# A gated cross-attention block with three PSUM banks for the scores, one for the FFN, and a rewritten order of its start

## Chip, cores and metric

The kernel runs on one core of a Trainium2 chip. The metric is the device time of one execution in microseconds; lower is better. Times come in sets of runs and stand as median with the lowest and highest.

## The reference

x is 32 x 64 x 512, ctx is 32 x 64 x 128, all in float32. The two gates and the scale are single numbers.

```python
def _L0_xattn_ref(pcd_up, pcd_down, Wq, Wk, Wv, Wskip):
    q = jnp.einsum('oc,bcn->bon', Wq, pcd_up)
    k = jnp.einsum('oc,bcm->bom', Wk, pcd_down)
    v = jnp.einsum('oc,bcm->bom', Wv, pcd_down)
    energy = jnp.einsum('bcn,bcm->bnm', q, k) / scale
    attention = jax.nn.softmax(energy, axis=-1)
    x = jnp.einsum('bnm,bcm->bcn', attention, v)
    return jnp.einsum('oc,bcn->bon', Wskip, pcd_up) + x
...
x = x + jnp.tanh(g_xattn[0]) * _L0_xattn_ref(_layernorm(x, axis=-1), ctx_1024, ...)
x = x + jnp.tanh(g_ffn[0]) * _L0_ffn_ref(_layernorm(x, axis=-1), kernel, scale)
```

The FFN is a product with a 512 x 512 matrix of +1 and -1, times the scale.

## The kernel before

The 32 batches go in 16 pairs; a pair's 2 x 64 channels fill the 128 partitions. The weights of queries and keys are multiplied once (`w_products`), so the keys come out of one matmul with that product (`make_keys`, in five groups of pairs) and x needs no query projection. `make_values` does the same for the values in four groups. Both go from PSUM to SBUF by copies on VectorE (`copy_keys`, `copy_values`).

For each pair t the steps are, with the engine that does them:

- VectorE: `measure_x` and `statistics` (mean and variance of x(t)), GpSimd: `rstd_of`, VectorE: `normalize`.
- TensorE: `scores`, eight matmuls, four for each of the two batches b = 0, 1 into that batch's bank.
- VectorE: `maxima(t, b)`, ScalarE: `exponentials(t, b)` with their sums, VectorE: `invert(t, b)`, GpSimd: `divide(t, b)`.
- TensorE: `turn_probs(t, b)`, ScalarE: `copy_probs(t, b)`, TensorE: `skip(t)` (the skip product, which begins the sum in `ps_attn[t % 2]`) and `values(t)` (which ends it), VectorE: `residual(t)`, which gives x1.
- VectorE: `measure_x1` and `statistics(t + 4)`, GpSimd: `rstd_of(t + 4)` and `normalize_x1`, ScalarE: `head` (the f16 head of x1), GpSimd: `rest` (its f16 remainder), SyncE: `turn`, two transposing DMAs, TensorE: `ffn(t)`, VectorE: `result(t)`, SyncE: `store(t)`.

Nothing schedules this at run time. The order of every engine's queue is the order in which the code issues the calls, and semaphores tie the queues together. From pair 4 on there is a loop over t on each engine; pairs 0 to 3 are written out by hand, since the keys and values of later pairs are made among them. In the loop TensorE does `scores(t)`, `values(t-2)`, `ffn(t-4)`, `turn_probs(t-1)`, `skip(t)`. An engine takes its queue in order, so an instruction that waits holds up all behind it.

The eight PSUM banks are two for scores, two for turned probabilities, two `ps_attn` and two `ps_ffn`. At the start the FFN's banks also take the values (`ps_ffn[0]`) and the keys (`ps_ffn[1]`). With one bank per batch, scores(t) has to wait until both exponentials of pair t-1 have read theirs:

```python
pe.wait_ge(exp_ready, 2 * t)
```

The gates are loaded by three DMAs of GpSimd's queue, each spread over 128 partitions. `keep_warm` issues matmuls on zeros while TensorE has nothing else to do.

Of the kernel before, what the change touches and what calls it, by code (L numbers as in the profile page):

```python
# [11 lines left out]
P = 128  # L12
# [3 lines left out]
def flamingo_gated_block(nc, x, ctx, g_xattn, g_ffn, Wq, Wk, Wv, Wskip, signs, scale, out):  # L16
# [18 lines left out]
    with ExitStack() as stack:  # L35
# [16 lines left out]
        gates = sbuf("gates", [P, 4])  # L52
# [40 lines left out]
        ps_values, ps_keys = ps_ffn  # L93
        late_turned = {LAST - 1 + b: ps_probs_t[b][:, :].rearrange("p (k m) -> p k m", k=NT) for b in range(2)}
        setup_banks = [ps_attn[0][:, 0:P], ps_probs_t[0][:, 0:C], ps_probs_t[1][:, 0:C]]
        last_halves = [(slice(0, N // 2), ps_ffn[1]), (slice(N // 2, N), ps_attn[0])]
# [5 lines left out]
        gates_loaded = sem("gates_loaded")  # L102
        signs_loaded = sem("signs_loaded")
# [47 lines left out]

        def measured(g):
            return slice(0 if g < PAIRS else 1, 2 if g >= AHEAD else 1)

        @block.sync
        def _(sp):
# [23 lines left out]
            load_ctx(0)  # L180
            sp.wait_ge(score_w_loaded, 32)
            load_x(1)
# [27 lines left out]
        def _(pe):  # L210
            def keep_warm(count):
                for _ in range(count):
                    pe.matmul(ps_ffn[0][:, 0:P], zeros[:, :], zeros[:, :], start=True, stop=True)

            def make_keys(k):
# [12 lines left out]
            def make_values(k):  # L228
# [4 lines left out]
                else:  # L233
                    pe.wait_ge(vals_ready, k)
                for i, t in enumerate(range(first, end)):
                    mm = pe.matmul(ps_values[:, i * P:(i + 1) * P], ctx_in[:, t, :], value_w[:, :], start=True, stop=True)
                mm.then_inc(vals_made, 1)

            def scores(t):
# [3 lines left out]
                else:  # L243
                    pe.wait_ge(keys_ready, t // 4 + 1)

                    pe.wait_ge(exp_ready, 2 * t)
                for j in range(NT):
                    for b, half in enumerate(halves):
                        mm = pe.matmul(ps_scores[b][:, j, :], up[half, t, j * P:(j + 1) * P], keys[half, t, :],  # L249
# [42 lines left out]
            def ffn(t, parts=(0, 1)):  # L292
                if 0 in parts:
# [3 lines left out]
                    elif t == 1:  # L297
                        pe.wait_ge(keys_ready, len(KEY_GROUPS) - 1)
                    else:
                        pe.wait_ge(out_ready, t - 1)  # L300
                for part in parts:
                    ffn_part(t, part, ps_ffn[t % 2])
# [13 lines left out]
            keep_warm(10)  # L316
# [4 lines left out]
            keep_warm(3)  # L321
            make_keys(0)
            keep_warm(2)
            scores(0)
# [365 lines left out]
```

## Time and profile before

| | us |
|---|---|
| median of 3 runs (lowest to highest) | 118.79 (118.54 to 118.85) |
| the profiled execution, its whole time | 118.33 |
| its span in the profile | 116.4 |
| TensorE busy in the span | 107.0 (92%) |
| VectorE busy | 89.7 (77%) |
| ScalarE busy | 72.5 (62%) |
| GpSimd busy | 80.6 (69%) |
| GpSimd per pair in the loop: rstd 0.69, x_normed 0.77 to 1.03, two divides of 1.04, flat_lo 1.16 | 4.7 to 5.0 |

The span is what the profiler sees between the first and the last instruction; some 2 us of the whole time lie around it. The granted clock of TensorE was at its upper level in all slices of the page. The busy time of TensorE is a modelled one and lies near its share of the span, so it says little on whether an instruction could have come sooner; for that one reads in the timeline when the same step recurs. The profile has the score matmuls at line L249, the maxima at L491, the reciprocals at L496, the exponentials at L386, normalize at L486, the copies of the values at L458, the divides at L620 and x_normed at L629.

### The profile page before, as it was taken

How to read it: one execution, taken by the hardware profiler on the slowest of the kernel's cores; microseconds unless marked ns; L12 is line 12 of the kernel's file. 1: busy time of each engine (PE TensorE's matmuls, PEld its weight loads, DVE VectorE, ACT ScalarE, POOL GpSimd, SP SyncE). 2: the span in 40 equal slices, each digit the busy share in tenths (PEclk: the TensorE clock that was granted, in tenths of full speed). 3: DMA queues.
4: the chain of work that ended last, by engine and by line, in shares of the span. 5: the costliest groups of instructions: out<-in, count | busy, mean ns of one | idle time of the engine just before them, and what ended most of it. 6: DMA issues, size and time to landing. Idle time of an engine off the chain costs nothing. (4 is left out here: it accounts for less than half of the span.)

```text
span 116.4 us, 2313 instructions
## 1 busy us (share of the span) xinstructions
PE 107.0 (92%) x702; PEld 62.1 (53%) x702; DVE 89.7 (77%) x236; ACT 72.5 (62%) x307; POOL 80.6 (69%) x94
## 2 busy tenths in 40 slices
PE   6896997969999999999999999999999999999980
PEld 6784482734746463646464645454545555633550
DVE  2349988987998879797969696969696968657960
ACT  0414557396859494949494949494949498951200
POOL 6401598359696969696969697979787899884100
PEclk9999999999999999999999999999999999999999
DMA  3255656610404545454648554542423343442243
GB/s 95 52 158 156 195 171 227 201 52 0 90 0 90 181 95 180 90 180 90 183 67 192 109 180 89 181 92 97 81 99 76 104 79 110 90 135 45 90 166 107
DMA packets 23180, 13.61 MB, mean 117 GB/s; under 512 B 16384, under 2 KB 19200, under 8 KB 23168
## 3 DMA queue, kind: packets, MB, share of 16 engines
q1 hardware_dynamic: 22624, 13.38, 42.4%
q10 hardware_dynamic: 448, 0.10, 0.4%
q8 instruction: 5, 0.08, 0.4%
q14 instruction: 7, 0.06, 0.2%
q0 software_dynamic: 96, 0.00, 0.1%
HBM read 5.60 MB, written 4.19 MB: 84 GB/s over the span
## 5 line engine op out<-in xcount | busy, mean ns | idle before, releaser
L386 ACT ACTIVATE probs<-ps_scores,minus_max 128x128 f32<-128x128 f32 x128 | 44.8, 375 | 5.3 <-DVE minus_max L491 5.3
L620 POOL TENSOR_TENSOR probs<-probs,inv_sums 128x512 f32<-128x512 f32 x32 | 33.6, 1050 | 9.6 <-DVE inv_sums L496 9.5
L386 ACT ACTIVATION_READ_ACCUMULATOR probs<-ps_scores,minus_max 128x1 f32 x128 | 27.7, 216 | 0.0
L249 PEld LDWEIGHTS ps_scores<-keys,up 64*128 64x128 f32 x256 | 15.9, 187 | 14.8 <-issue 14.0
L615 POOL TENSOR_TENSOR rstd<-var_eps,minus_half 128x2 f32<-128x2 f32 (+1 forms) x20 | 12.7, 636 | 15.2 <-DVE var_eps L481 15.2
L491 DVE TENSOR_REDUCE minus_max<-ps_scores 128x4 f32<-128x512 f32 x32 | 20.6, 682 | 2.0 <-PE ps_scores L249 1.9
L249 PE MATMUL ps_scores<-keys,up 64*128 64x128 f32 x256 | 18.6, 283 | 2.7 <-ACT probs L386 2.5
L401 ACT ACTIVATE flat_hi<-x_normed 128x512 f16<-128x512 f32 x14 | 8.8, 630 | 18.4 <-POOL x_normed L629 18.4
L394 ACT ACTIVATE probs_t<-ps_probs_t 128x512 f32<-128x512 f32 x32 | 18.2, 631 | 3.2 <-PE ps_probs_t L266 3.2
L275 PE MATMUL ps_attn<-probs_t,vals 128*64 128x512 f32 x64 | 17.3, 617 | 0.5 <-ACT probs_t L394 0.5
L266 PEld LDWEIGHTS ps_probs_t<-ident,probs 128*128 128x128 f32 x128 | 14.9, 141 | 5.0 <-POOL probs L620 1.4
L266 PE MATMUL ps_probs_t<-ident,probs 128*128 128x128 f32 x128 | 16.9, 273 | 0.1
L258 PE MATMUL ps_attn<-up,skip_w 128*128 128x512 f32 x32 | 16.5, 597 | 0.1
L637 POOL TENSOR_TENSOR flat_lo<-x_normed,flat_hi 128x512 f16<-128x512 f32 x14 | 16.2, 1157 | 0.0
L287 PE MATMUL ps_ffn<-signs_sb,turned_hi 128*128 128x512 f16 (+1 forms) x64 | 16.1, 374 | 0.0
L287 PE MATMUL ps_ffn<-signs_sb,turned_lo 128*128 128x512 f16 (+1 forms) x64 | 16.0, 373 | 0.0
L629 POOL TENSOR_SCALAR x_normed<-x,minus_mean,rstd 128x512 f32<-128x512 f32 x15 | 14.2, 945 | 1.6
L496 DVE RECIPROCAL inv_sums<-sums 128x4 f32<-128x4 f32 x32 | 5.6, 174 | 10.3 <-ACT probs L386 10.3
L463 DVE BATCH_NORM_STATS2 moments<-x_all 128x6 f32<-128x512 f32 x16 | 10.9, 679 | 3.0 <-DMA x_all<-in_x 3.0
L500 DVE TENSOR_TENSOR x<-ps_attn,x_all 128x512 f32<-128x512 f32 x16 | 10.9, 678 | 2.3 <-PE ps_attn L275 2.3
L287 PEld LDWEIGHTS ps_ffn<-signs_sb,turned_hi 128*128 128x128 f16 x64 | 5.3, 97 | 13.6 <-issue 9.7
L505 DVE SCALAR_TENSOR_TENSOR x_all<-ps_ffn,ffn_gain,x 128x512 f32<-128x512 f32 x15 | 10.9, 725 | 0.4 <-PE ps_ffn L287 0.4
(56 smaller groups left out, 94.8 us busy)
## 6 DMA issues: line engine op xcount, KB each, us to landing
x_all<-in_x SPq DMA_DIRECT2D x16, 256.0 KB, 2.9
out<-x_all SPq DMA_DIRECT2D x15, 256.0 KB, 2.2
ctx_in<-in_ctx SPq DMA_DIRECT2D x1, 512.0 KB, 3.6
ctx_in<-in_ctx SPq DMA_DIRECT2D x1, 256.0 KB, 3.0
signs_raw<-in_L_ffn_kernel SPq DMA_DIRECT2D x1, 256.0 KB, 2.9
out<-x_all SPq DMA_DIRECT2D x2, 128.0 KB, 1.9
turned_hi<-flat_hi SPq DMA_TRANSPOSE x14, 2.4
turned_lo<-flat_lo SPq DMA_TRANSPOSE x14, 2.4
```

The source lines that it names most:

```text
L249: mm = pe.matmul(ps_scores[b][:, j, :], up[half, t, j * P:(j + 1) * P], keys[half, t, :], start=True, stop=True)
L258: pe.matmul(ps_attn[t % 2][:, :], skip_w[:, :], up[:, t, :], start=True, stop=False, skip_group_check=True)
L266: mm = pe.transpose(ps_probs_t[b][:, j * P:(j + 1) * P], probs[:, t % 2, b, j, :], ident[:, :])
L275: mm = pe.matmul(ps_attn[t % 2][half, :], vals[:, t, half], probs_t[:, t % 2, b, :], start=False, stop=True, skip_group_check=True)
L287: mm = pe.matmul(sums_to[:, cols], turned[:, t % 2, k, :], signs_sb[:, k, cols], start=part == 0 and k == 0, stop=part == 1 and k == NT - 1)
L386: last = nc.scalar.activation(probs[:, t % 2, b, j, :], ps_scores[b][:, j, :], ACT.Exp, bias=minus_max[:, t, b, j:j + 1], accum_out=sums[: ...
L394: nc.scalar.activation(probs_t[:, t % 2, b, :], ps_probs_t[b][:, :], ACT.Copy).then_inc(probs_t_ready[b], 1)
L491: nc.vector.tensor_reduce(minus_max[:, t, b, :], ps_scores[b][:, :, :], AX_X, ALU.max, negate=True).then_inc(max_ready, 1)
L615: nc.gpsimd.tensor_tensor(rstd[:, g, cols], var_eps[:, g, cols], minus_half[:, cols], ALU.pow).then_inc(rstd_ready, 1)
L620: nc.gpsimd.tensor_tensor(probs[:, t % 2, b, :, :], probs[:, t % 2, b, :, :], inv_sums[:, t, b, :, None].broadcast_to([P, NT, M]), ALU.mul ...
L629: nc.gpsimd.tensor_scalar(x1_normed[:, t % 2, :], x1[:, t, :], minus_mean[:, t + AHEAD, 1:2], rstd[:, t + AHEAD, 1:2], ALU.add, ALU.mult). ...
L637: nc.gpsimd.tensor_tensor(flat_lo[:, t % 2, :], x1_normed[:, t % 2, :], flat_hi[:, t % 2, :], ALU.subtract).then_inc(lo_ready, 1)
```

## The change

**Banks.** The scores take three banks in turn: batch b of pair t uses bank (2t + b) mod 3, and scores(t) waits for the first half of the exponentials of pair t-1 only. The FFN has one bank, so `ffn(t)` waits for result(t-1); the last FFNs use scores banks that are free by then. Values of groups 0 and 1 now go through `ps_attn[1]`, those of groups 2 and 3 and all keys through the one `ps_ffn`, which adds waits between them.

**Start.** The gates are loaded by SyncE onto one partition and spread by a matmul with a row of ones. x(1) is loaded before the wait for the score weights. TensorE turns the value and skip weights before scores(0), and scores(1) comes before skip(0) and make_keys(2). Keys and values of the later groups are made earlier.

**Loop.** On VectorE, one reciprocal takes both halves of a pair, behind the statistics, and normalize(t+1) stands behind that. On GpSimd both divides stand behind normalize_x1.

```diff
-        ps_scores = [bank(f"ps_scores{b}", [P, NT, M]) for b in range(2)]
+        ps_scores = [bank(f"ps_scores{k}", [P, NT, M]) for k in range(3)]
...
-        ps_ffn = [bank(f"ps_ffn{k}", [P, N]) for k in range(2)]
+        ps_ffn = bank("ps_ffn", [P, N])
...
+        late_ffn = {LAST - 2: scores_banks[(2 * LAST + 2) % 3], LAST - 1: scores_banks[2 * LAST % 3]}
+        gates_spread = scores_banks[2][:, 0:3]
...
+        def scores_bank(t, b):
+            return ps_scores[(2 * t + b) % 3]
+        def values_bank(k):
+            return ps_attn[1] if k < 2 else ps_ffn
+        def ffn_bank(t):
+            return late_ffn.get(t, ps_ffn)
...
             load_ctx(0)
+            for k, scalar in enumerate((g_xattn, g_ffn, scale)):
+                sp.dma_start(gates[:, k:k + 1], scalar[None, :]).then_inc(gates_loaded, 16)
+            load_x(1)
             sp.wait_ge(score_w_loaded, 32)
-            load_x(1)
...
+                if k == 4:
+                    pe.wait_ge(vals_ready, 3)
                 pe.matmul(ps_keys[:, 0:(end - first) * M], score_w[:, :],
...
+                if k >= 2:
+                    pe.wait_ge(keys_ready, k + 1)
...
-                    pe.wait_ge(exp_ready, 2 * t)
+                    pe.wait_ge(exp_ready, 2 * t - 1)
...
-                    elif t == 1:
-                        pe.wait_ge(keys_ready, len(KEY_GROUPS) - 1)
+                    elif t < LAST - 2:
+                        pe.wait_ge(out_ready, t)
...
+            pe.wait_ge(gates_loaded, 48)
+            pe.wait_ge(consts_set, 2)
+            pe.matmul(gates_spread, ones_row[:, :], gates[:, 0:3], start=True, stop=True).then_inc(gates_made, 1)
...
             for t in range(4, PAIRS):
-                if t < LAST:
-                    normalize(t + 1)
                 maxima(t, 0)
                 maxima(t, 1)
                 residual(t - 2)
-                invert(t, 0)
                 measure_x1(t - 2)
                 if t + 2 < PAIRS:
                     measure_x(t + 2)
                 statistics(t + 2)
-                invert(t, 1)
+                invert(t)
+                if t < LAST:
+                    normalize(t + 1)
                 result(t - 4)
...
-            for t in range(2, PAIRS):
-                divide(t, 0)
+            for t in range(3, PAIRS):
                 rstd_of(t + 2)
                 normalize_x1(t - 2)
+                divide(t, 0)
                 divide(t, 1)
                 rest(t - 2)
```

TensorE from scores(1) to scores(2). `ps_probs_t<-ident,probs` is turn_probs, `ps_attn<-up,skip_w` is skip, `ps_attn<-probs_t,vals` is values, `<-ctx_in,score_w` is make_keys and `<-value_w,ctx_in` is make_values. Before:

```order
L224 MATMUL ps_ffn<-ctx_in,score_w 128x512
L249 MATMUL ps_scores<-keys,up 128x128 x8
L266 MATMUL ps_probs_t<-ident,probs 128x128 x8
L236 MATMUL ps_ffn<-value_w,ctx_in 128x128 x4
L258 MATMUL ps_attn<-up,skip_w 128x512
L275 MATMUL ps_attn<-probs_t,vals 64x512 x2
L249 MATMUL ps_scores<-keys,up 128x128 x8
```

And now:

```order
L274 MATMUL ps_scores<-keys,up 128x128 x8
L283 MATMUL ps_attn<-up,skip_w 128x512
L243 MATMUL ps_ffn<-ctx_in,score_w 128x512
L291 MATMUL ps_probs_t<-ident,probs 128x128 x8
L258 MATMUL ps_attn<-value_w,ctx_in 128x128 x4
L283 MATMUL ps_attn<-up,skip_w 128x512
L300 MATMUL ps_attn<-probs_t,vals 64x512 x2
L243 MATMUL ps_ffn<-ctx_in,score_w 128x512
L274 MATMUL ps_scores<-keys,up 128x128 x8
```

skip(0) and make_keys(2) moved from ahead of scores(1) to behind it, make_keys(3) from behind scores(2) to ahead of it, and the values of group 1 share `ps_attn[1]` with the skip(1) behind them.

VectorE at the same place, from maxima(1) to residual(0). `up` is normalize's output, `inv_sums` that of invert. Before:

```order
L491 TENSOR_REDUCE minus_max<-ps_scores 128x4 x2
L486 TENSOR_SCALAR up<-x_all,mean_var,rstd 128x512
L496 RECIPROCAL inv_sums<-sums 128x4
L452 COPY keys<-ps_ffn 128x512
L463 BN_STATS moments<-x_all 128x6
L473 BN_AGGR mean_var<-moments 128x2
L481 TENSOR_SCALAR var_eps<-mean_var 128x1
L458 COPY vals<-ps_ffn 128x512
L496 RECIPROCAL inv_sums<-sums 128x4
```

And now:

```order
L521 TENSOR_REDUCE minus_max<-ps_scores2 128x4
L521 TENSOR_REDUCE minus_max<-ps_scores0 128x4
L516 TENSOR_SCALAR up<-x_all,mean_var,rstd 128x512
L482 COPY keys<-ps_ffn 128x512
L526 RECIPROCAL inv_sums<-sums 128x4
L488 COPY vals<-ps_attn1 128x512
L493 BN_STATS moments<-x_all 128x6
```

The copy of the keys moved ahead of the first reciprocal and the copy of the values ahead of the measurement; it stays behind the reciprocal.

VectorE in the loop, one period from the residual on. Before:

```order
L500 TENSOR_TENSOR x1<-ps_attn0,x_all 128x512
L496 RECIPROCAL inv_sums<-sums 128x4
L467 BN_STATS moments<-x1 128x6
L463 BN_STATS moments<-x_all 128x6
L473 BN_AGGR mean_var<-moments 128x2
L476 BN_AGGR mean_var<-moments 128x2
L480 TENSOR_SCALAR minus_mean<-mean_var 128x1
L481 TENSOR_SCALAR var_eps<-mean_var 128x2
L496 RECIPROCAL inv_sums<-sums 128x4
L505 SCALAR_TENSOR_TENSOR x_all<-ps_ffn0,ffn_gain,x1 128x512
L486 TENSOR_SCALAR up<-x_all,mean_var,rstd 128x512
```

And now:

```order
L531 TENSOR_TENSOR x1<-ps_attn1,x_all 128x512
L497 BN_STATS moments<-x1 128x6
L493 BN_STATS moments<-x_all 128x6
L503 BN_AGGR mean_var<-moments 128x2
L506 BN_AGGR mean_var<-moments 128x2
L510 TENSOR_SCALAR minus_mean<-mean_var 128x1
L511 TENSOR_SCALAR var_eps<-mean_var 128x2
L526 RECIPROCAL inv_sums<-sums 128x8
L516 TENSOR_SCALAR up<-x_all,mean_var,rstd 128x512
L536 SCALAR_TENSOR_TENSOR x_all<-ps_ffn,ffn_gain,x1 128x512
```

The reciprocal that stood between residual and the measurements is gone, one with both halves stands behind var_eps, and normalize comes right behind it and ahead of result instead of behind result.

## Rows read from the trace of the kernel before

**Rows 1.** Timeline, TensorE's scores: start us, duration us, engine, line, operation, [idle <-releaser]

```profile
7.87 1.16 PE L249 MATMUL ps_scores<-keys,up 64*128 64x128 f32 x16
...
14.10 1.16 PE L249 MATMUL ps_scores<-keys,up 64*128 64x128 f32 x16
...
31.60 1.16 PE L249 MATMUL ps_scores<-keys,up 64*128 64x128 f32 x16
...
42.93 1.16 PE L249 MATMUL ps_scores<-keys,up 64*128 64x128 f32 x16
...
95.92 1.16 PE L249 MATMUL ps_scores<-keys,up 64*128 64x128 f32 x16 [0.15 <-ACT probs L386]
```

**Rows 2.** ScalarE waits, 48.8 to 95.9: waiter, releaser, us, times, longest

```profile
ACT flat_hi L401 <- POOL x_normed L629: 12.0, 8, 1.5
```

**Rows 3.** Timeline, one period of the loop, VectorE, GpSimd and ScalarE

```profile
41.40 0.18 DVE L496 RECIPROCAL inv_sums<-sums 128x4 f32<-128x4 f32 x1 [0.85 <-ACT probs L386]
...
43.13 0.16 DVE L481 TENSOR_SCALAR var_eps<-mean_var 128x2 f32<-128x2 f32 x1
...
44.16 1.03 POOL L629 TENSOR_SCALAR x_normed<-x,minus_mean,rstd 128x512 f32<-128x512 f32 x1
...
45.23 0.63 ACT L401 ACTIVATE flat_hi<-x_normed 128x512 f16<-128x512 f32 x1 [1.50 <-POOL x_normed L629]
...
45.77 0.35 ACT L386 ACTIVATE probs<-ps_scores,minus_max 128x128 f32<-128x128 f32 x1
...
47.29 0.18 DVE L496 RECIPROCAL inv_sums<-sums 128x4 f32<-128x4 f32 x1 [0.85 <-ACT probs L386]
```

**Rows 4.** Timeline, from scores(3) to its exponentials

```profile
25.81 1.16 PE L249 MATMUL ps_scores<-keys,up 64*128 64x128 f32 x16 [1.06 <-ACT probs L386]
...
27.01 1.29 DVE L491 TENSOR_REDUCE minus_max<-ps_scores 128x4 f32<-128x512 f32 x2 [1.14 <-PE ps_scores L249]
...
27.75 0.35 ACT L386 ACTIVATE probs<-ps_scores,minus_max 128x128 f32<-128x128 f32 x1
...
30.40 0.24 ACT L386 ACTIVATION_READ_ACCUMULATOR probs<-ps_scores,minus_max 128x1 f32 x1
```

**Rows 5.** Busy by stretch: length, PE, PEld, DVE, ACT, POOL, clock, DMA

```profile
7.80:31.60 23.80, 20.83 (x148) 13.29 (x147) 20.53 (x54) 15.05 (x72) 14.19 (x18) 1.00 0.48 143
```

**Rows 6.** Timeline of the start, all engines

```profile
9.61 0.69 DVE L491 TENSOR_REDUCE minus_max<-ps_scores 128x4 f32<-128x512 f32 x1
...
12.19 1.12 PE L258 MATMUL ps_attn<-up,skip_w 128*128 128x512 f32 x2
...
12.85 0.52 DVE L486 TENSOR_SCALAR up<-x_all,mean_var,rstd 128x512 f32<-128x512 f32 x1
...
15.88 0.60 ACT L394 ACTIVATE probs_t<-ps_probs_t 128x512 f32<-128x512 f32 x1 [2.64 <-PE ps_probs_t L266]
...
17.01 1.02 PE L258 MATMUL ps_attn<-up,skip_w 128*128 128x512 f32 x2
...
19.59 0.68 DVE L458 COPY vals<-ps_ffn 128x512 f32<-128x512 f32 x1
```

**Rows 7.** Timeline, normalize(4) beside work of GpSimd

```profile
28.15 1.17 POOL L637 TENSOR_TENSOR flat_lo<-x_normed,flat_hi 128x512 f16<-128x512 f32 x1
...
28.82 0.78 DVE L486 TENSOR_SCALAR up<-x_all,mean_var,rstd 128x512 f32<-128x512 f32 x1
```

**Rows 8.** Timeline of the last pair, GpSimd and TensorE

```profile
101.35 0.77 POOL L629 TENSOR_SCALAR x_normed<-x,minus_mean,rstd 128x512 f32<-128x512 f32 x1
...
102.02 1.08 PE L275 MATMUL ps_attn<-probs_t,vals 128*64 128x512 f32 x4
...
102.08 1.04 POOL L620 TENSOR_TENSOR probs<-probs,inv_sums 128x512 f32<-128x512 f32 x1
...
103.17 0.66 PE L266 MATMUL ps_probs_t<-ident,probs 128*128 128x128 f32 x4
```

**Rows 9.** DMA issues: tile, queue, size, median us to landing

```profile
wq_sb<-in_L_xattn_Wq ACTq DMA_DIRECT2D x1, 16.0 KB, 4.5
```

More of the change, by code:

```diff
@@ L212, in keep_warm @@
                 for _ in range(count):
-                    pe.matmul(ps_ffn[0][:, 0:P], zeros[:, :], zeros[:, :], start=True, stop=True)
+                    pe.matmul(ps_attn[1][:, 0:P], zeros[:, :], zeros[:, :], start=True, stop=True)
             def make_keys(k):
@@ L234, in make_values @@
                     pe.wait_ge(vals_ready, k)
+                if k >= 2:
+                    pe.wait_ge(keys_ready, k + 1)
                 for i, t in enumerate(range(first, end)):
-                    mm = pe.matmul(ps_values[:, i * P:(i + 1) * P], ctx_in[:, t, :], value_w[:, :], start=True, stop=True)
+                    mm = pe.matmul(values_bank(k)[:, i * P:(i + 1) * P], ctx_in[:, t, :], value_w[:, :], start=True, stop=True)
                 mm.then_inc(vals_made, 1)
@@ L338, in _ @@
             make_values(1)
+            pe.wait_ge(vals_ready, 2)
             skip(1)
             values(0)
+            make_keys(3)
             scores(2)
-            make_keys(3)
             turn_probs(1, 0)
@@ L347, in _ @@
             skip(2)
+            make_keys(4)
+            make_values(3)
             scores(3)
             values(1)
-            make_keys(4)
             turn_probs(2, 0)
             turn_probs(2, 1)
-            make_values(3)
             skip(3)
@@ L523, in _ @@
             statistics(1)
+            maxima(0, 0)
             dve.wait_ge(tanh_ready, 1)
-            nc.vector.tensor_tensor(ffn_gain[:, :], tanh_gates[:, 1:2], gates[:, 2:3], ALU.mult).then_inc(gain_ready, 1)
-            maxima(0, 0)
+            nc.vector.tensor_tensor(ffn_gain[:, :], tanh_gates[:, 1:2], gates_spread[:, 2:3],
+                                    ALU.mult).then_inc(gain_ready, 1)
             block_diagonal(value_w, 1)
@@ L540, in _ @@
             normalize(2)
-            invert(1, 0)
             copy_keys(2)
+            invert(1, (0,))
+            copy_values(1)
             measure_x(3)
             statistics(3)
-            copy_values(1)
-            invert(1, 1)
+            invert(1, (1,))
             residual(0)
             measure_x1(0)
+            copy_keys(3)
             maxima(2, 0)
@@ L554, in _ @@
             statistics(4)
-            invert(2, 0)
-            copy_keys(3)
+            invert(2, (0,))
             copy_values(2)
-            invert(2, 1)
+            invert(2, (1,))
+            copy_keys(4)
+            copy_values(3)
             maxima(3, 0)
@@ L562, in _ @@
             residual(1)
-            normalize(4)
-            invert(3, 0)
             measure_x1(1)
@@ L567, in _ @@
             statistics(5)
-            copy_keys(4)
-            copy_values(3)
-            invert(3, 1)
+            invert(3)
+            normalize(4)
             dve.wait_ge(gain_ready, 1)
             for t in range(4, PAIRS):
-                if t < LAST:
-                    normalize(t + 1)
                 maxima(t, 0)
```

65 lines of the change are left out of this document (38 added, 27 removed).

## Prediction, made before the changed kernel had run

> **What bounds the kernel now.** I read the starts of the score matmuls first, because each pair of batches has one such group on TensorE and the same work lies between two of them. I write S(t) for the start of scores(t). S(0) is 7.87, S(1) 14.10, S(4) 31.60, S(6) 42.93 and S(15) 95.92 [rows 1]. From S(4) to S(6) a period is (42.93 - 31.60) / 2 = 5.66 us, and TensorE has no gap there, so 5.66 is its own work per pair. Over all eleven periods the mean is (95.92 - 31.60) / 11 = 5.85. So the loop soon leaves TensorE's pace.
>
> The next view is what ScalarE waits for late in the loop: 12.0 us in 8 waits, each for GpSimd's x_normed [rows 2]. The ring behind that is in [rows 3], one period in order of time. VectorE's first reciprocal (41.40) waits for the first half of the exponentials. Behind it in VectorE's order stand both measurements, and var_eps starts at 43.13. GpSimd's x_normed follows at 44.16, ScalarE's flat_hi at 45.23, the next exponentials at 45.77, and the reciprocal again at 47.29. The ring is 47.29 - 41.40 = 5.89 us long, 0.23 more than TensorE needs. This ring bounds the loop from the seventh pair on.
>
> **The loop after the change.** invert(t) is now one instruction for both halves and stands behind the statistics, and normalize(t+1) stands behind it. The measurements no longer wait for exponentials, so the old ring is cut: x_normed depends on nothing later than maxima and residual. The third scores bank lets scores(t) start when the first half of exp(t-1) is done. But scores(t) also needs normalize(t), and normalize(t) now stands behind a reciprocal of both halves. So the freedom of the bank isn't used, and a new ring closes. Its pieces, from the end of exp(t-1): reciprocal 0.05 later (an estimate from the 0.04 between other ends and starts, such as 25.81 + 1.16 = 26.97 to 27.01 in [rows 4]); 0.09 to normalize; 0.52 for normalize, as at 12.85 [rows 6]; about 0.13 to TensorE; 27.01 - 25.81 = 1.20 from the start of scores to the first maximum; 27.75 - 27.01 = 0.74 to the first exponential; 30.40 + 0.24 - 27.75 = 2.89 for eight exponentials with their reads [rows 4]. The sum is 5.62. TensorE's own 5.66 is just above that, and the VectorE order takes 5.89 less the 0.85 that it idled, so 5.04 [rows 3]. GpSimd's five operations fill about 4.9 and stand behind var_eps. The FFN's single bank costs nothing in this sum: result(t-5) stands right behind normalize(t), which scores(t) needs anyway, and scores and values (about 2.1 us) lie between it and the FFN.
>
> With two rings within 0.05 us of each other I take 5.70 per period. Eleven periods are 62.7 against 64.3 before. **Loop: -1.6 us.** The bounds are 5.66 (-2.1) and 5.86 (+0.1); the second is the case that normalize runs at 0.78 beside GpSimd work, as at 28.82 [rows 7].
>
> **The start.** This is the largest term. Before, TensorE was busy 20.83 of the 23.80 us between S(0) and S(4) [rows 5], so it idled 2.97. The work in that stretch stays the same, but its order changes, so I add up the new gaps.
>
> S(0) first: the two weight transposes now stand ahead of it and cost 0.2. S(0) is 8.08. Loading the gates by SyncE and spreading them by one small matmul lies beside the wait for score_w, so I cost it at nothing; if it were uncovered it would cost about 0.2. x(1) is measured before maxima(0,0), so that is no longer late: 8.08 + 1.20 = 9.28, against 9.61 [rows 6].
>
> - value_w comes 0.6 behind maxima(0,0) as before and takes 0.57: the values matmuls start at 10.66, gap 0.5.
> - scores(1) waits for normalize(1), which keeps its distance 12.85 - 9.61 = 3.24 from maxima(0,0) [rows 6], plus 0.1 for ffn_gain between them. normalize(1) ends at 13.1, and S(1) is 13.27. That is 0.8 earlier than before, but skip(0) and make_keys(2), 14.10 - 12.19 = 1.91 us [rows 1, 6], which filled this gap, now stand behind scores(1). Gap 1.5.
> - So the first probabilities are transposed later. copy_probs(0,0) was 15.88 - 14.10 = 1.78 behind S(1) and is now 1.78 + 1.91 behind: 13.27 + 3.69 = 16.96, against 15.88 [rows 6]. ScalarE takes exp(1,0) behind it, so that starts at 16.96 + 0.50 = 17.46, with its four exponentials done at 18.9 (1.5 as from 45.77 to 47.29 [rows 3]).
> - TensorE reaches skip(1) at 13.27 + 1.91 + (17.01 - 14.10) = 18.1 [rows 1, 6]. skip(1) now has to wait until the values have been copied out of ps_attn1, and on VectorE copy_values(1) stands behind invert(1,0), which waits for exp(1,0). Copy at 19.0, plus 0.68 [rows 6], plus 0.1: skip(1) at 19.9. Gap 1.7, with values(0), keys and scores(2) queued behind it. S(2) is 22.8.
> - maxima(2,0) is then at 24.0, and copy_values(2), behind normalize(3), measure_x(4), the statistics and invert(2,0), at 26.9. make_keys(4) waits for it now, since both write the one FFN bank: TensorE is there at 26.6, the copy ends at 27.6. Gap 1.1. make_values(3) waits in turn for the copy of those keys (28.9 to 29.5). Gap 0.9. S(3) is 30.6.
> - S(4) already runs by the new ring, 5.65 behind S(3), where TensorE has only about 4 us of work since the keys and values were moved ahead. Gap 1.7. S(4) is 36.2.
>
> The gaps add up to 0.5 + 1.5 + 1.7 + 1.1 + 0.9 + 1.7 = 7.4, less 2.97, plus 0.2 for S(0): **start +4.6 us**, the same as 36.2 - 31.6. The bounds: +3.2 if each wait is resolved 0.25 sooner, +5.6 if wq comes later. It was already the load that TensorE waited for, 4.5 us [rows 9], and x(1) now travels beside it; a microsecond is the most I give that, since DMA was little used there.
>
> **The tail.** GpSimd's order in the last period is now rstd, x_normed, divide, divide, where the first divide used to come ahead of x_normed. x_normed(13) starts at about S(15) + 5.0 (maxima 1.2, residual 1.2, measure_x1 0.7, statistics 1.1, rstd 0.8). The first divide is 102.08 - 101.35 = 0.73 behind it [rows 8] and takes 1.04. So TensorE turns probs(15,0) at S(15) + 6.8, values(14) follow 0.5 later, and the second turn 1.02 behind those at S(15) + 8.4. Before it was 103.17 - 95.92 = 7.25 [rows 1, 8]. What follows hangs on that turn in both kernels. **Tail: +1.1 us**, between 0.4 (if values(14) slip in beside the second divide) and 1.4.
>
> **Sum.** 4.6 - 1.6 + 1.1 = +4.1. Against the profiled execution's own 118.33 that is 122.4. Its time is 0.46 below the median 118.79, so for a median I put it between the two: 122.7.
>
> **A rule against this change.** Where normalize overlaps GpSimd it took 0.78 at 28.82 [rows 7] against 0.52 at 12.85 [rows 6], when GpSimd began only after it. The Trainium skill, page GPSIMD Engine Reference, section Specifications, says that GpSimd's SBUF interfaces are shared with VectorE and that they contend with VectorE instructions in a two-port mode. By that rule a normalize on the critical ring, next to GpSimd's rstd, would stretch each time, and the sum would be the first rival's below. The trace agrees in size, but where the VectorE instruction began first, as at 12.85, it didn't stretch.
>
> **Rivals.**
> - *The new ring is longer than TensorE's work.* With normalize at 0.78 a period is 5.62 + 0.26 = 5.88, the loop gains nothing, and the time is 122.7 + 11 x 0.18 = 124.7. For it: normalize is now on the ring. Against it: rstd starts 0.05 after normalize, not ahead of it. Chance 0.15.
> - *The start loses nothing.* The place is the reciprocal of exp(1,0) in front of copy_values(1). If it came by 17.3, when VectorE reaches it, rather than at 19.0, then skip(1) would not wait, and the following copies would all move up. If all of the 4.6 went, the time would be 118.1, and with the gap before S(1) gone too, 117: faster than before. It would need exp(1,0) at 15.8, thus the first turn ahead of skip and keys, which the order doesn't have. Chance 0.07.
> - *The start loses about half*, because single waits are met sooner than I worked out: 120 to 121.2. Chance 0.10.
> - *wq late by the new load of x(1)*, or two of the costs together: 123.8 to 126. Chance 0.08.
> - The forecast, 121.2 to 124: chance 0.60.
>
> The range reaches from 120.9 to 124.9: it takes in the forecast, most of the first rival and the edge of the third. About 0.3% is what a measurement of this kernel can tell from no change. Faster by more than that 0.06, within it 0.03, slower 0.91.
>
> **What would show it.** Right: S(1) near 13.3, S(2) near 22.8, S(4) near 36, TensorE idle for 1.5 to 1.8 us before scores(1) and skip(1) with DVE as the releaser, periods of 5.66 to 5.75 in the loop with ScalarE no longer waiting for x_normed, and the second turn of the last pair 8.4 after S(15). Wrong: periods of 5.85 or more (then the new ring is longer), S(4) before 34 (then I laid waits in series that overlap), or an S(0) beyond 8.4 (then the loads collide).

## The result, and the profile after

The changed kernel took **123.84 us** (median of 4 executions, 123.6 to 124.1) beside 118.82 for the kernel before (4 executions, 118.54 to 119.24). The ratio is 1.042, 95% interval 1.038 to 1.046: slower. The forecast was 122.7 with a range of 120.9 to 124.9. Some executions here are disturbed and up to some per cent longer; each median below is over all executions, each ratio over the undisturbed ones of both kernels alone, so the two need not agree to the last digit.

The profiled execution took 123.98 with a span of 122.2. I divide the difference of the two profiled executions, 123.98 - 118.33 = 5.65 us, at the same marks as the prediction did. The timeline of TensorE's scores in the kernel after answers to [rows 1]:

```profile
7.15 1.16 PE L274 MATMUL ps_scores<-keys,up 64*128 64x128 f32 x16
...
12.23 1.16 PE L274 MATMUL ps_scores<-keys,up 64*128 64x128 f32 x16 [1.35 <-DVE up L516]
...
21.74 1.16 PE L274 MATMUL ps_scores<-keys,up 64*128 64x128 f32 x16
...
30.28 2.08 PE L274 MATMUL ps_scores<-keys,up 64*128 64x128 f32 x16
...
36.81 1.16 PE L274 MATMUL ps_scores<-keys,up 64*128 64x128 f32 x16 [1.34 <-DVE up L516]
...
99.17 1.16 PE L274 MATMUL ps_scores<-keys,up 64*128 64x128 f32 x16
```

| part | before | after | difference | forecast |
|---|---|---|---|---|
| S(0) | 7.87 | 7.15 | -0.72 | +0.2 |
| S(0) to S(4) | 23.73 | 29.66 | +5.93 | +4.4 |
| loop, S(4) to S(15) | 64.32 | 62.36 | -1.96 | -1.6 |
| S(15) to the last VectorE end | 17.63 | 18.84 | +1.21 | +1.1 |
| from there to the end of the span | 2.85 | 4.19 | +1.34 | 0 |
| outside the span | 1.93 | 1.78 | -0.15 | 0 |
| sum | | | +5.65 | +4.1 |

(The last VectorE end is the end of the last half's addition, 117.53 + 0.48 = 118.01 here and 113.55 before.)

**The start.** The waits stand where the prediction put them. These rows of the timeline are TensorE's with a gap, and what released them (two more gaps, 1.35 and 1.34, are in the rows above):

```profile
9.75 1.13 PE L258 MATMUL ps_attn<-value_w,ctx_in 128*128 128x128 f32 x8 [0.59 <-DVE value_w L475]
...
15.78 0.60 ACT L424 ACTIVATE probs_t<-ps_probs_t 128x512 f32<-128x512 f32 x1 [3.79 <-PE ps_probs_t L291]
...
17.81 0.18 DVE L526 RECIPROCAL inv_sums<-sums 128x4 f32<-128x4 f32 x1 [1.72 <-ACT probs L416]
17.90 0.66 DVE L488 COPY vals<-ps_attn 128x512 f32<-128x512 f32 x1
...
18.61 1.13 PE L283 MATMUL ps_attn<-up,skip_w 128*128 128x512 f32 x2 [1.54 <-DVE vals L488]
...
26.64 1.10 PE L243 MATMUL ps_ffn<-ctx_in,score_w 128*128 128x512 f32 x2 [0.96 <-DVE vals L488]
...
28.61 1.74 PE L258 MATMUL ps_ffn<-value_w,ctx_in 128*128 128x128 f32 x8 [0.88 <-DVE keys L482]
```

Read the middle four rows as one chain. ScalarE gets the first turned probabilities at 15.78, and the exponentials of pair 1 stand behind that copy. VectorE sits 1.72 us in front of a reciprocal of 0.18, and the copy of the values that TensorE needs is queued behind it. The gaps of TensorE are 0.59, 1.35, 1.54, 0.96, 0.88 and 1.34; forecast were 0.5, 1.5, 1.7, 1.1, 0.9 and 1.7. Their sum is 6.66 us; forecast was 7.4.

One thing in these rows was not foreseen: the values matmuls at 28.61 took 1.74 us, the same form at 9.75 took 1.13, and scores(3) took 2.08 instead of 1.16. The windows by the microsecond (length, PE, PEld, DVE, ACT, POOL, clock, DMA) show a lower clock there:

```profile
28.00:29.00 1.00, 0.39 (x3) 0.42 (x4) 0.47 (x1) 0.00 (x0) 1.00 (x2) 0.98 0.00 0
29.00:30.00 1.00, 1.00 (x7) 1.00 (x5) 0.00 (x0) 0.03 (x1) 0.83 (x2) 0.50 0.00 0
30.00:31.00 1.00, 1.00 (x8) 0.78 (x9) 0.61 (x1) 0.60 (x1) 0.32 (x1) 0.50 0.00 0
31.00:32.00 1.00, 1.00 (x14) 1.00 (x10) 0.08 (x1) 0.00 (x0) 0.84 (x1) 0.50 0.06 10
32.00:33.00 1.00, 1.00 (x8) 0.28 (x6) 0.59 (x1) 0.00 (x0) 0.00 (x0) 0.82 0.62 121
```

From 29 to about 32.4 the granted clock is 0.50, thus 1.2 GHz instead of 2.4 (the last window, with 0.82, holds 0.36 us of it). Before it fell TensorE had idled 1.54, 0.96 and 0.88 us within 12 us.

**The loop.** The window from S(4) to S(15), with the same columns:

```profile
36.80:99.20 62.40, 62.39 (x420) 33.87 (x420) 52.78 (x130) 49.71 (x210) 51.09 (x57) 1.00 0.50 118
```

What ScalarE waits for in that window (us in total, times, longest):

```profile
ACT flat_hi L431 <- POOL x_normed L660: 9.1, 11, 0.8
ACT probs L416 <- DVE minus_max L521: 3.6, 11, 0.3
```

And VectorE's normalize in it (minimum, median and maximum in ns, first and last start):

```profile
L516 DVE TENSOR_SCALAR up<-x_all,mean_var,rstd x11: 495/496/499, 41.9 to 98.6; 128x512 f32<-128x512 f32 x11
```

TensorE is busy for 62.39 of 62.40 us. It sets the period, 62.36 / 11 = 5.67. ScalarE still waits for x_normed once per period, but at most 0.8 us where it was 1.5 [rows 2]; what is left costs nothing. The eleven normalizes take 0.50 us each, none is stretched.

Another operation is shorter than before, which neither [rows 3] nor the prediction remarks on: x_normed. In the kernel before, each normalize of the loop starts 0.07 us ahead of an x_normed on GpSimd, and that x_normed takes 1.03 us, in all ten periods between S(5) and S(15) (the last row is GpSimd's group from 36 to 92 us: busy us, mean ns, idle us):

```profile
49.99 0.55 DVE L486 TENSOR_SCALAR up<-x_all,mean_var,rstd 128x512 f32<-128x512 f32 x1
...
50.06 1.03 POOL L629 TENSOR_SCALAR x_normed<-x,minus_mean,rstd 128x512 f32<-128x512 f32 x1
...
L629 POOL TENSOR_SCALAR x_normed<-x,minus_mean,rstd 128x512 f32<-128x512 f32 x10 | 10.3, 1033 | 1.0
```

In the changed kernel normalize is over when x_normed starts, and x_normed takes 0.77. Only the twelfth, at 98.54, starts beside a normalize (98.57), and it takes 1.01. One period in order of time, beside [rows 3]:

```profile
41.83 0.20 DVE L526 RECIPROCAL inv_sums<-sums 128x8 f32<-128x8 f32 x1
41.92 0.70 POOL L646 TENSOR_TENSOR rstd<-var_eps,minus_half 128x2 f32<-128x2 f32 x1 [0.98 <-DVE var_eps L511]
41.95 0.50 DVE L516 TENSOR_SCALAR up<-x_all,mean_var,rstd 128x512 f32<-128x512 f32 x1
...
42.50 1.16 PE L274 MATMUL ps_scores<-keys,up 64*128 64x128 f32 x16
...
42.72 0.77 POOL L660 TENSOR_SCALAR x_normed<-x,minus_mean,rstd 128x512 f32<-128x512 f32 x1
...
43.71 1.29 DVE L521 TENSOR_REDUCE minus_max<-ps_scores 128x4 f32<-128x512 f32 x2 [0.60 <-PE ps_scores L274]
...
44.43 0.37 ACT L416 ACTIVATE probs<-ps_scores,minus_max 128x128 f32<-128x128 f32 x1 [0.27 <-DVE minus_max L521]
```

**The tail.** Timeline of the last pair, GpSimd and TensorE, beside [rows 8]:

```profile
104.21 0.77 POOL L660 TENSOR_SCALAR x_normed<-x,minus_mean,rstd 128x512 f32<-128x512 f32 x1
104.94 2.04 POOL L651 TENSOR_TENSOR probs<-probs,inv_sums 128x512 f32<-128x512 f32 x2
106.04 0.66 PE L291 MATMUL ps_probs_t<-ident,probs 128*128 128x128 f32 x4 [1.13 <-POOL probs L651]
106.62 1.08 PE L300 MATMUL ps_attn<-probs_t,vals 128*64 128x512 f32 x4
...
107.63 0.66 PE L291 MATMUL ps_probs_t<-ident,probs 128*128 128x128 f32 x4
...
117.53 0.48 DVE L637 SCALAR_TENSOR_TENSOR x_all<-ps_scores,ffn_gain,x 128x256 f32<-128x256 f32 x1
```

The first turn waits 1.13 for GpSimd's divide, the values matmuls come between the turns, and the second turn starts 107.63 - 99.17 = 8.46 behind S(15), forecast 8.4. Behind the last VectorE instruction the waits of SyncE's queue show the last store:

```profile
SPq L35 <- DMA out<-x_all: 3.4, 1, 3.4
```

In the kernel before that wait was 1.8 us.

### The profile page after: what moved, and what is told of

It is laid out like the page before. It is cut to its first block and busy times, and to the rows that moved or that the text cites. A ratio compares the mean times of both kernels' runs of the same rounds, so it can differ in the third digit from the quotient of the medians.

```text
span 122.2 us, 2304 instructions
## 1 busy us (share of the span) xinstructions
PE 108.6 (89%) x696; PEld 62.5 (51%) x696; DVE 89.8 (74%) x224; ACT 74.0 (61%) x307; POOL 75.8 (62%) x91
## 3 DMA queue, kind: packets, MB, share of 16 engines
HBM read 5.60 MB, written 4.19 MB: 80 GB/s over the span
## 5 line engine op out<-in xcount | busy, mean ns | idle before, releaser
L651 POOL TENSOR_TENSOR probs<-probs,inv_sums 128x512 f32<-128x512 f32 x32 | 32.9, 1048 | 10.3 <-DVE inv_sums L526 10.3
L274 PE MATMUL ps_scores<-keys,up 64*128 64x128 f32 x256 | 19.5, 294 | 2.7 <-DVE up L516 2.7
L312 PE MATMUL ps_ffn<-signs_sb,turned_hi 128*128 128x512 f16 (+1 forms) x56 | 14.1, 374 | 0.0
L312 PE MATMUL ps_ffn<-signs_sb,turned_lo 128*128 128x512 f16 (+1 forms) x56 | 14.0, 372 | 0.0
L660 POOL TENSOR_SCALAR x_normed<-x,minus_mean,rstd 128x512 f32<-128x512 f32 x15 | 11.8, 787 | 1.6
L497 DVE BATCH_NORM_STATS2 moments<-x 128x6 f32<-128x512 f32 x16 | 11.1, 694 | 0.6
L312 PEld LDWEIGHTS ps_ffn<-signs_sb,turned_hi 128*128 128x128 f16 x56 | 4.5, 97 | 13.1 <-issue 9.7
L536 DVE SCALAR_TENSOR_TENSOR x_all<-ps_ffn,ffn_gain,x 128x512 f32<-128x512 f32 x13 | 9.6, 741 | 0.0
```

What stands on the lines that cost most here:

```text
L274: mm = pe.matmul(scores_bank(t, b)[:, j, :], up[half, t, j * P:(j + 1) * P], keys[half, t, :], start=True, stop=True)
L312: mm = pe.matmul(sums_to[:, cols], turned[:, t % 2, k, :], signs_sb[:, k, cols], start=part == 0 and k == 0, stop=part == 1 and k == NT - 1)
L651: nc.gpsimd.tensor_tensor(probs[:, t % 2, b, :, :], probs[:, t % 2, b, :, :], inv_sums[:, t, b, :, None].broadcast_to([P, NT, M]), ALU.mul ...
L660: nc.gpsimd.tensor_scalar(x1_normed[:, t % 2, :], x1[:, t, :], minus_mean[:, t + AHEAD, 1:2], rstd[:, t + AHEAD, 1:2], ALU.add, ALU.mult). ...
```

## Experiments

Each S below is from the run's own timeline, each ratio is against the kernel before measured beside it. "After" is the changed kernel, "before" the other.

**1. Is the third bank used?** After, with the wait that two banks would need:

```diff
-                    pe.wait_ge(exp_ready, 2 * t - 1)
+                    pe.wait_ge(exp_ready, 2 * t)
```

> The changed kernel, but scores(t) waits for both halves of exp(t-1), as two banks would need. My theory: the third scores bank is not used, because normalize(t), which scores(t) needs too, already stands behind both halves. Then the period of the loop stays 5.67 us and the time stays 123.8 (within 0.3). Rival, the third bank carries the loop's gain: the period goes back to 5.85 or more, 11 x 0.18 = 2.0 us longer, 125.8.

123.66 us, ratio 1.037 (1.027 to 1.047). From S(4) 37.77 to S(15) 100.13 are 62.36 us, the period 5.67, to the hundredth that of after. The freedom of the bank is worth nothing here: scores(t) waits for normalize(t) behind the reciprocal of both halves.

Something else went on in this run. The start was slow: S(0) 8.67, with these rows of the timeline

```profile
8.67 2.08 PE L274 MATMUL ps_scores<-keys,up 64*128 64x128 f32 x16
...
12.19 1.74 PE L258 MATMUL ps_attn<-value_w,ctx_in 128*128 128x128 f32 x8
```

though the windows of that stretch state a clock of 1.00. These are the two durations seen at clock 0.50 above. The clock column is blind to the first microseconds of the other runs as well: it states 1.00 throughout the start of before and after, while the warming matmuls on zeros take 421 ns each from 2 to 4 us and 292 to 300 ns from 6 to 7 us. In this run four records of them still take 1.22 us at 7.52, where four take 0.71 at 6.51 in after. So its slow start looks like the usual one, lasting longer. And in the same execution the clock did not fall at 29: S(2) to S(4) took 37.77 - 24.23 = 13.54.

**2. The copy ahead of the reciprocal.** After, with copy_values(1) moved up on VectorE:

```diff
-            invert(1, (0,))
             copy_values(1)
+            invert(1, (0,))
```

> The changed kernel with copy_values(1) ahead of invert(1,0) on VectorE. My theory: skip(1) waits only for that copy, which stands behind exp(1,0) by order alone. The values are made at 17.07, so the copy would run from 17.1 to 17.8 and skip(1) start at 17.9, not 18.61: 0.7 less, 123.1, and up to 1.7 less again if the clock of TensorE no longer falls at 29 us. Rival, the waits of the start lie in parallel with others: no change, 123.8.

123.29 us, ratio 1.033 (1.021 to 1.045). S(1) to S(2) took 21.06 - 12.32 = 8.74 against 9.51: -0.77, as expected. S(2) to S(4) took 13.55 against 15.07. Nothing was changed there; what is gone in the profiled execution are the 1.5 us at half clock. They are not gone for good: another of the four executions had a mean clock of 0.986, as the profile of experiment 3 has, in which the clock fell.

**3. The last period as before.** After, with GpSimd's first divide ahead of x_normed in the last period and VectorE's reciprocal there by halves:

```diff
                 residual(t - 2)
+                if t == LAST:
+                    invert(t, (0,))
                 measure_x1(t - 2)
...
-                invert(t)
+                invert(t) if t < LAST else invert(t, (1,))
...
+                if t == LAST:
+                    divide(t, 0)
                 rstd_of(t + 2)
                 normalize_x1(t - 2)
-                divide(t, 0)
+                if t < LAST:
+                    divide(t, 0)
                 divide(t, 1)
```

> The changed kernel, its last period as before the change on VectorE and GpSimd (one reciprocal per half, the first divide ahead of rstd and x_normed). My theory: the second turn of the last pair comes 7.3 behind S(15) instead of 8.46, and the end with it, so 1.2 less: 122.6. Rival, the end hangs on x_normed of pair 14 or on the store rather than on the divides: 123.8.

121.93 us, ratio 1.027 (1.017 to 1.037). S(15) is 99.17 as in after, the second turn 106.43, so 7.26 behind it, and the last VectorE end 116.81: -1.20. That is the tail's term. The clock fell here again, and at the same place: 0.50 in each microsecond from 29 to 32, scores(3) at 30.29 with 2.08.

**4. The new loop alone.** Before, with the order of VectorE and GpSimd of after for the loop, two scores banks and two FFN banks:

```diff
             for t in range(4, PAIRS):
-                if t < LAST:
-                    normalize(t + 1)
...
                 residual(t - 2)
-                invert(t, 0)
                 measure_x1(t - 2)
...
                 statistics(t + 2)
-                invert(t, 1)
+                invert_both(t)
+                if t < LAST:
+                    normalize(t + 1)
...
-            for t in range(2, PAIRS):
-                divide(t, 0)
...
+            for t in range(4, PAIRS):
                 rstd_of(t + 2)
                 normalize_x1(t - 2)
+                divide(t, 0)
                 divide(t, 1)
```

> The kernel before with nothing but the new order inside the loop on VectorE and GpSimd: two scores banks, two FFN banks, the old start. My theory: the order alone gives the period of 5.67, so the loop takes 62.4 instead of 64.3 (-1.96), the last period costs +1.2, S(4) stays 31.6: 118.8 - 0.75 = 118.1. Rival, the period needs the third bank: the loop keeps 5.85 and the tail's cost remains, 120.0.

118.46 us, ratio 1.000 (0.994 to 1.006). S(4) is 31.25, S(15) 93.60: 62.35 us, period 5.67. The whole gain of the loop comes with the order alone. Two things change with that order, and this run does not part them: the measurements no longer wait for exponentials, and normalize no longer starts beside x_normed, which takes 0.77 here too. The second turn is 102.06 - 93.60 = 8.46 behind S(15), so the tail's cost comes with the order as well. VectorE ends at 112.44, 1.11 before that of before, but the span is 116.3: the last store took 1.0 longer. The time was expected at 118.1; by the ratio there is no difference.

**5. The same with the old last period.** As 4, the last period as in 3 (the edit is against 4):

```diff
                 residual(t - 2)
+                if t == LAST:
+                    invert(t, 0)
                 measure_x1(t - 2)
...
-                invert_both(t)
+                invert_both(t) if t < LAST else invert(t, 1)
...
+                if t == LAST:
+                    divide(t, 0)
                 rstd_of(t + 2)
                 normalize_x1(t - 2)
-                divide(t, 0)
+                if t < LAST:
+                    divide(t, 0)
```

> The kernel before with the new order inside the loop but its own order in the last period, two scores banks and two FFN banks. My theory (the loop's gain and the tail's cost are both order alone): S(4) to S(15) takes 62.4, the second turn of the last pair comes 7.25 behind S(15), and VectorE's last result ends 2.0 us earlier than before. The time falls by 2.0 if the last store lands as fast as in the profile of before (1.9 us), by 1.0 if it takes 2.7 to 2.9 as in the runs since. Rival: the tail's cost comes from the loop's new phase, not from the order of the last period: no gain over the kernel with the loop order alone.

117.22 us, ratio 0.987 (0.982 to 0.992): faster than before, by less than the 2.0 us that VectorE gains, since the last store waited 2.9 us. The loop took 62.38, the second turn is 101.19 - 93.92 = 7.27 behind S(15), the last VectorE end is 111.57.

**6. The gates by SyncE.** Before, with the three DMAs of the gates moved from GpSimd's queue to SyncE's:

```diff
+            for k, scalar in enumerate((g_xattn, g_ffn, scale)):
+                sp.dma_start(gates[:, k:k + 1], scalar[None, :].broadcast_to([P, 1])).then_inc(gates_loaded, 16)
...
-            for k, scalar in enumerate((g_xattn, g_ffn, scale)):
-                pool.dma_start(gates[:, k:k + 1], scalar[None, :].broadcast_to([P, 1])).then_inc(gates_loaded, 16)
```

> The kernel before, with only the three small DMAs of the gates moved from GpSimd's queue to SyncE's. Theory A, the work of GpSimd's queue delayed wq: wq lands in 2.9 us as in the changed kernel, the weight product starts at 4.3 instead of 5.9, and S(0) at 6.3 to 7.2 instead of 7.87. Theory B, wq landed earlier because of something else in the change (x(1), the order of TensorE) or by chance: the weight product stays at 5.9.

118.38 us, ratio 0.996 (0.992 to 1.000). The table of DMA issues gives for the load that TensorE waited for [rows 9]

```profile
wq_sb<-in_L_xattn_Wq ACTq DMA_DIRECT2D x1, 16.0 KB, 2.8
```

and yet S(0) stayed at 7.87. The timeline says what holds it:

```profile
1.03 4.63 PE L215 MATMUL ps_ffn<-zeros 128*128 128x128 f32 x20 [1.03 <-DVE zeros L515]
5.60 0.48 PE L321 MATMUL ps_attn<-wq_sb,wk_sb 64*64 64x64 f32 x4
```

The ten warming matmuls on zeros (keep_warm(10), 20 records) run until 5.66, and the weight product stands behind them. The earlier load moved the product from 5.89 to 5.60 only; the same twenty records took 4.22 us in the first profile of before and 4.63 here and in the second profile of before (11), where the product starts at 5.61 with wq landed in 3.9. So theory A is right about wq and wrong about the product and S(0).

**7. Loop, tail and gates together.** As 5, with the gates as in 6 and x(1) loaded early (the edit is against 5):

```diff
+            for k, scalar in enumerate((g_xattn, g_ffn, scale)):
+                sp.dma_start(gates[:, k:k + 1], scalar[None, :].broadcast_to([P, 1])).then_inc(gates_loaded, 16)
+            load_x(1)
             sp.wait_ge(score_w_loaded, 32)
-            load_x(1)
...
-            for k, scalar in enumerate((g_xattn, g_ffn, scale)):
-                pool.dma_start(gates[:, k:k + 1], scalar[None, :].broadcast_to([P, 1])).then_inc(gates_loaded, 16)
```

> The same, and the gates' DMAs moved from GpSimd's queue to SyncE's and x(1) loaded ahead of the wait for the score weights. My theory: the load of wq lands at 4.3 instead of 5.85, S(0) comes 0.7 to 1.2 earlier and the whole chain with it, so 0.7 to 1.0 less than with the loop and tail order alone. Rival: the start is bound later by VectorE, and the earlier S(0) is lost before S(4): no difference.

116.45 us, ratio 0.978 (0.970 to 0.985). S(0) is 7.99, the product again starts at 5.60, so the expectation of an earlier S(0) was wrong for the reason of 6. S(0) to S(4) took 23.19. That stretch was 23.18 in 6, 23.34 in 11, 23.79 in 5 and 23.73 in the first profile of before, so 0.4 us of it vary between profiles of one kernel, and what these edits gain over 5 isn't pinned to a cause.

**8. Both cures of the start.** After, with skip(0) and make_keys(2) ahead of scores(1), and the copy as in 2:

```diff
-            scores(1)
             skip(0)
             make_keys(2)
+            scores(1)
...
-            invert(1, (0,))
             copy_values(1)
+            invert(1, (0,))
```

> The changed kernel with skip(0) and make_keys(2) ahead of scores(1) on TensorE again, and copy_values(1) ahead of invert(1,0). My theory: the first turn comes at 14.1 instead of 15.14, exp(1,0) 1.0 earlier, skip(1) at 17.3 instead of 18.61, so S(2) 1.3 earlier than in the changed kernel at 20.4, 0.6 earlier than with the copy alone. S(2) to S(4) stays at the 13.6 of that run, since the waits on the one FFN bank are untouched, and S(4) is 34.0. Rival: exp(1,0) isn't what the start waits for, and S(2) stays at 21.1.

120.17 us, ratio 1.004 (0.999 to 1.008), 10 executions. S(0) to S(2) took 20.16 - 6.89 = 13.27 against 14.59, -1.32 as expected, and S(2) to S(4) 13.54. S(0) to S(4) is 26.81 instead of 29.66: the two gaps and the clock are about half of the 5.93, the other waits stay.

**9. The gaps filled.** After, with matmuls on zeros in the two last gaps ahead of scores(3), and a wait in front of them for the exponentials that still read the bank they write. The kernel's own work and waits are the same:

```diff
...
+            pe.wait_ge(exp_ready, 4)
+            keep_warm(3, ps_scores[0][:, 0, :])
             make_keys(4)
+            keep_warm(3, ps_scores[0][:, 0, :])
             make_values(3)
```

> The changed kernel with three matmuls on zeros, into a scores bank that is free there, in the gap ahead of make_keys(4) and three more in the gap ahead of make_values(3). My theory: TensorE's clock fell to half from 28.98 to 32.2 in the changed kernel because of the run of gaps in its start. With the gaps filled it stays at full, so make_values(3) takes 1.0 and scores(3) 1.2 instead of 1.7 and 2.1, S(2) to S(4) takes 13.5 to 13.8 instead of 15.07, and the time is up to 1.5 less in those executions in which it fell: 122.4. Rival, the clock falls for another reason: S(2) to S(4) stays at 15.1 or gets longer by the matmuls that were added, 124.

121.6 us, ratio 1.022 (1.015 to 1.029). S(2) is 21.55, and the timeline goes on

```profile
26.46 1.10 PE L243 MATMUL ps_ffn<-ctx_in,score_w 128*128 128x512 f32 x2 [0.29 <-DVE vals L491]
27.39 0.83 PE L230 MATMUL ps_scores<-zeros 128*128 128x128 f32 x6
28.43 1.13 PE L258 MATMUL ps_ffn<-value_w,ctx_in 128*128 128x128 f32 x8 [0.21 <-DVE keys L485]
29.49 1.16 PE L274 MATMUL ps_scores<-keys,up 64*128 64x128 f32 x16
```

with all durations those of the full clock. S(2) to S(4) is 13.55. With more work the kernel is faster than after: the interval of its ratio ends at 1.029, that of after begins at 1.038. Not all of that is the clock. The two profiles differ by 3.38 us, of which S(2) to S(4) is 1.52; the stretch behind the last VectorE end, which varies by itself (11), is 1.7. The mean clock of its 4 executions was 1.00 in each, where 3 of the 4 of after had 0.982 or 0.983.

A mean clock has to be read with care. It also takes in the stretch behind TensorE's last matmul: in experiment 10 the window from 112 to 114.6, with TensorE idle, has 0.50, and with 1.00 everywhere else the mean is 0.989. The fall at 29 alone gives 0.986 (3). Counted by 0.986 or less, the clock fell in 7 of 12 executions with the gaps as they are (after, 1 and 3) and in none of 4 here. That favours the gaps as a condition, but four executions are few. And the fall shows little in the times: the one execution of after with a mean clock of 1.00 took 123.6, the next 123.71; its span was shorter, 121.1 beside 121.9 to 122.3, but 2.5 us lay around it instead of 1.8.

**10. Fewer warming matmuls.** As 7, with 7 and 2 instead of 10 and 3, which the changed kernel has too:

```diff
-            keep_warm(10)
+            keep_warm(7)
...
-            keep_warm(3)
+            keep_warm(2)
```

> The best kernel so far (the old start, the new loop order, the old last period, gates by SyncE, x(1) early) with 7 and 2 warming matmuls as in the changed kernel, instead of 10 and 3. My theory: wq lands at 4.3 there, but the tenth warming matmul ends at 5.6 and holds the weight product; with seven the product starts at 4.4 and S(0) comes 0.9 to 1.2 earlier, 0.7 less in all, 115.7. Rival: with fewer warming matmuls the start runs at half clock, in some executions or all, and S(0) to S(1) takes 1 to 2 us longer, 117 or more, with a wider spread.

115.88 us, ratio 0.975 (0.969 to 0.981), the lowest of all, though its interval overlaps that of 7. The product starts at 4.32, S(0) is 6.82, S(4) 30.38, S(15) 92.73, the last VectorE end 110.37, 0.8 earlier than in 7.

**11. The kernel before once more**, unchanged, for its last store. A single execution.

> The kernel before, unchanged, for a second profile of it. If the last store's landing (1.9 us in the first profile, 2.7 to 2.9 in most others) depends on the kernel, it is 1.9 again; if it varies by execution, it can be either. S(4) and the period of 5.85 should repeat within 0.3.

119.25 us, VectorE end 113.19, span 117.4. The wait of SyncE's queue, which was 1.8 in the first profile of the same kernel:

```profile
SPq L35 <- DMA out<-x_all: 3.2, 1, 3.2
```

So this wait differs by 1.4 us between two executions of one kernel. Over all profiles it is 1.4 to 1.8 in the first of before and in 6, 8 and 9, and 2.7 to 3.5 in after and the seven others (1 to 5, 7, 10), and 3.2 here. The +1.34 of the table can't be charged to the change. Why the store lands at one or the other time stays open.

## Why the prediction was right, and where its terms were off

Direction, size and the order of the waits came out as forecast; 123.84 lies 1.1 above 122.7. The sum of the table is 1.55 above the forecast's 4.1, from these steps. That the result lies inside the range owes something to luck: S(0) came 0.9 earlier than forecast for one reason, and the clock and the last store added 1.5 and 1.3 for others.

- **The loop, -1.96 for -1.6: right.** The two rings of 5.62 and 5.66 did not add anything to one another; the period is 5.67, not 5.70. Experiments 1 and 4 show that the order brings it and the third bank brings nothing. Why the order brings it is argued, not shown. The prediction put it to the cut ring. But the old ring of 5.89 held x_normed at 1.03; with the 0.77 that the new order gives, it would be 5.63 by the same rows (an estimate), below TensorE's 5.66. Taking normalize away from x_normed might have been enough by itself, and no run tries it.
- **The waits of the start: right in place and order, and the total right by luck.** S(0) to S(4) was forecast at 28.12. Experiment 9, with the same waits at full clock, has 35.10 - 6.97 = 28.13, and the stretches are near: S(1) to S(2) 9.51 for 9.53, S(2) to S(4) 13.55 for 13.4. But two errors cancel in it. The gaps were 6.66 us, 0.74 less than forecast, and TensorE's own work was more than before: 21.47 us busy in experiment 2, where the clock did not fall, for 20.78 before. The chain of first turn, exponentials, reciprocal, copy, skip(1) is shown by experiment 2 (-0.77 when the reciprocal goes behind the copy) and by 8 (-1.32 with both). That the single FFN bank makes the last two gaps (0.96 and 0.88) rests on the waits and their releasers alone; a kernel with two banks there was not tried.
- **"The work in that stretch stays the same": the step that failed.** I added gaps to work of a fixed duration. TensorE was busy 23.00 us between S(0) and S(4), 2.2 more than before: 0.7 of it also at full clock (above), and 1.5 in the profiled execution by the half clock. By the mean clock the same happened in 3 of 4 executions. Nothing in the trace of before showed it, its clock was 1.00 in that stretch [rows 5], but its gaps there summed to 2.97 and mine to 7.4. Experiment 9 favours the gaps as a condition of it, with four executions. They don't decide it alone: with the same gaps one execution of after and three of the four in experiment 1 had a mean clock of 0.998 or 1.00.
- **"S(0) is 8.08": wrong by 0.9, in the other direction.** I cost the gates' way by SyncE at nothing, since it lay beside the wait for wq. It was part of the cause of that wait: wq lands in 2.6 to 3.0 where the gates travel by SyncE (after, 1 to 3 and 6 to 10) and in 4.5, 4.1, 4.4 and 3.9 where they travel by GpSimd's queue (before, 4, 5 and 11). I had also passed over the warming matmuls, 10 and 3 before and 7 and 2 after; without that cut the earlier landing is worth nothing (6 and 7), with it 1.17 us (7.99 to 6.82 in 10). In the changed kernel the product starts 1.57 earlier (4.32 for 5.89). Of that the two transposes take back 0.27 (I had 0.2) and the small matmul that spreads the gates 0.31, which I had put at nothing beside a wait that was no longer there. S(0) also varies between executions of one order: 7.15, 7.24, 7.15, 6.97 and 6.89 (after, 2, 3, 9, 8), and 8.67 in 1. This error hid more than half of the one above.
- **The tail, +1.21 for +1.1: right.** Experiment 3 gives -1.20 when undone. Between 4 and 5 VectorE's end moves by 112.44 - 111.57 = 0.87, with S(15) 0.32 later in 5, so 1.19.
- **The last store, +1.34, was not in the sum**, and rightly so by experiment 11, since it varies without a change.

**The rivals.** The stretched normalize fell: 496 ns in the loop, eleven times. GpSimd's rstd starts even 0.03 us ahead of it, where I had it 0.05 behind, and lies beside it for its whole length. What the Trainium skill says in the page GPSIMD Engine Reference, section Specifications, of contention in a two-port mode is not seen for this pair. It is seen where normalize meets a GpSimd operation of 128x512: normalize(4) of before took 0.78 where it started inside flat_lo [rows 7], and x_normed took 1.03 instead of 0.77 each time that a normalize started 0.07 ahead of it. So contention did matter in this case, on the side of GpSimd and in the kernel before. That rstd escapes because its output is 128x2 fits these rows, but no run tests it. "The start loses nothing" and "half" fell, since each gap was there. "wq late" was the wrong way round: it came 1.6 us earlier.

What the case adds up to: the start costs 5.93 - 0.72 = 5.21 us. Loop and tail together bring -0.75, and with the last period left as it was, the loop's order makes the kernel 1.3% faster than before (5), with the gates, an early x(1) and fewer warming matmuls 2.5% (10).

## What to carry to other kernels

A further buffer helps only where the wait that it relaxes is the last one to end; here another operand, queued behind a reciprocal, ended later, and the new order and banks cost the start 5 us. Look at an operation's duration in every place where it stands: one that is a third longer in the loop than elsewhere may have a neighbour that can be moved. When an order written by hand is changed for the loop, work through the first and the last period apart, instruction by instruction, asking at each waiting one what is queued behind it. Filler matmuls are work like any other: count them when a load gets earlier, and when gaps are added to TensorE, allow for some microseconds at its lower clock.

## What the runs showed of the hardware

- TensorE's granted clock went to 0.50 from 29 to about 32.4 us after gaps none of which was longer than 1.54 us, and came back, in 7 of 12 executions by the mean clock. With three matmuls on zeros in each of two gaps it stayed at 1.00 in 4 of 4 (9).
- In experiment 1 the matmuls of the start had the durations of half clock (scores 2.08, values 1.74) while the profile stated 1.00. In before and after, too, the warming matmuls took 421 ns each from 2 to 4 us and 292 to 300 from 6 to 7 us, all at a stated 1.00. The durations are the safer sign.
- A 16 KB load on ScalarE's queue landed in 3.9 to 4.5 us beside three loads of 0.5 KB on GpSimd's queue, and in 2.8 to 2.9 with these on SyncE's queue (6, 7 and 10); with three loads of a single number each on SyncE's queue it was 2.6 to 3.0 (after, 1 to 3, 8 and 9).
- An x_normed of 128x512 on GpSimd took 1.03 us where VectorE's normalize of 128x512 started 0.07 us ahead of it (ten times in before), 1.01 where normalize started 0.03 behind it, and 0.77 in the changed kernel's other eleven. Normalize took 0.50 beside an rstd of 128x2 that started 0.03 us ahead of it.
- The last 128 KB stores landed in 1.7 to 2.0 us or in 2.7 to 2.9, in different executions of the same kernel too.
